# Attention kernel: row sums of a unit in one chunk of 32-column tiles, and the ends of rounds in another order

## The edit

All four row sums of a unit (two heads, two halves of the queries) are one chunk at the end of round 0 of the unit after, each in its own 32-column tile; `acc` gets a second buffer. Projections end rounds 0, 0, 1 and 2 in the order query, key, key, query; output projections end round 3. `c` has one buffer, loaded by halves. Weights are loaded and split a unit later, and v comes in two parts. The minimum over the two key halves is a reduction. Post-processing and values end other rounds.

```diff
-POST = {(0, 3): [("t", 0), ("t", 1)], (1, 1): [("b", 0), ("b", 1)],
...
+POST = {(1, 1): [("t", 0), ("t", 1)], (2, 1): [("b", 0), ("b", 1)], (2, 2): [("f1", 0), ("f1", 1)],
...
+VALUES = {(5, 3): (0, 2), (6, 0): (2, 3), (6, 1): (3, 6), (6, 2): (6, 8), (6, 3): (8, 10), (7, 0): (10, 11),
+          (7, 1): (11, 14), (7, 2): (14, 16)}
...
-        ones = sb("ones", [128, 64])
+        ones = sb("ones", [128, 32])
-        acc = sb("acc", [128, 2, 2, HALF])
+        acc = sb("acc", [128, 2, 2, 2, HALF])
-        c_all = sb("c_all", [128, 2, 2, SEQ])
+        c_all = sb("c_all", [128, 2, SEQ])
...
+            if n + 1 < UNITS:
+                out += [("proj", 4 * (n + 1) + o) for o in ((0, 1), (2,), (3,), ())[r]]
             if r == 0 and n:
-                out.append(("sum", 2 * n - 1))
-            if r == 2:
-                out.append(("sum", 2 * n))
-                if n:
-                    out += [("op", 2 * n - 2), ("op", 2 * n - 1)]
-            if r < 2 and n + 1 < UNITS:
-                out += [("proj", 4 * (n + 1) + 2 * r), ("proj", 4 * (n + 1) + 2 * r + 1)]
+                out.append(("sum", n - 1))
+            if r == 3 and n:
+                out += [("op", 2 * n - 2), ("op", 2 * n - 1)]
...
+            def spread_sums(m):
+                sp.wait_ge(sum_cp, m + 1)
+                for g in range(4):
+                    sp.dma_start(rc[32 * g:32 * g + 32, m % 2, :],
+                                 srow[32 * g:32 * g + 1, m % 2 * HALF:(m % 2 + 1) * HALF]).then_inc(rc_in, 16)
...
-            def sums(c, dst):
-                n, half = c // 2, c % 2
-                for h in range(2):
+            def sums(n, dst):
+                for g in range(4):
+                    h, half = g // 2, g % 2
                     pe.wait_ge(add_done[half][h], 7 * (n + 1))
-                    last = nc.tensor.matmul(dst[64 * h:64 * h + 64, :], ones[:, :], acc[:, half, h, :], start=True, stop=True)
+                    last = nc.tensor.matmul(dst[32 * g:32 * g + 32, :], ones[:, :], acc[:, n % 2, half, h, :],
+                                            start=True, stop=True, tile_position=(0, 32 * g))
                 last.then_inc(sum_mm, 1)
...
-                    nc.vector.tensor_tensor(m_hi[:, half, :, :], mx[:, half, :, :, 0], mx[:, half, :, :, 1],
-                                            ALU.min).then_inc(m_done, 1)
+                    nc.vector.tensor_reduce(m_hi[:, half, :, :], mx[:, half, :, :, :], AX, ALU.min).then_inc(m_done, 1)
...
                     if r == 1 and n:
-                        reciprocals(2 * n - 1)
-                    if r == 3:
-                        reciprocals(2 * n)
+                        reciprocals(n - 1)
...
-                    if n and r == 0:
-                        normalise(2 * n - 2)
-                    if n and r == 2:
-                        normalise(2 * n - 1)
+                    if n and r == 0 and n + 1 < UNITS:
+                        split_w(n + 1)
                     if r % 2 == 0:
                         first_sums(n, r, 0)
                         first_sums(n, r, 1)
+                        if n and r == 2:
+                            normalise(2 * n - 2)
+                            normalise(2 * n - 1)
```

More of the change, by code:

```diff
@@ L19 @@
 FIRST_MAX = 11
-POST = {(0, 3): [("t", 0), ("t", 1)], (1, 1): [("b", 0), ("b", 1)],
[L22 to L25, removed]
+POST = {(1, 1): [("t", 0), ("t", 1)], (2, 1): [("b", 0), ("b", 1)], (2, 2): [("f1", 0), ("f1", 1)],
+        (2, 3): [("f1", 2), ("f1", 3)], (3, 1): [("f1", 4), ("f1", 5), ("f1", 6)], (3, 2): [("f1", 7), ("f2", 0)],
+        (3, 3): [("f2", 1)], (4, 1): [("t", 2), ("t", 3)], (5, 1): [("b", 2), ("b", 3)]}
+VALUES = {(5, 3): (0, 2), (6, 0): (2, 3), (6, 1): (3, 6), (6, 2): (6, 8), (6, 3): (8, 10), (7, 0): (10, 11),
+          (7, 1): (11, 14), (7, 2): (14, 16)}
 M2, PV = 4, 5
@@ L57, in build @@
         c_dram = nc.dram_tensor("c_scratch", [LAYERS, HEADS, 3, SEQ], f32).ap()
-        rec_dram = nc.dram_tensor("reciprocal_scratch", [4, 2, HALF], f32).ap()
+        rec_dram = nc.dram_tensor("reciprocal_scratch", [4, 4, HALF], f32).ap()
         ident = sb("ident", [128, 128])
@@ L92, in build @@
         srow = sb("srow", [128, SEQ])
-        rc = sb("rc", [128, 2, 8])
-        rcp = sb("rcp", [128, 2, 8])
+        rc = sb("rc", [128, 2, 16])
+        rcp = sb("rcp", [128, 2, 16])
         rb = sb("rb", [128, 2, HALF])
@@ L114, in build @@
         rt3 = sb("rt3", [128, 16])
-        flat_acc = acc[:, :, :, :].rearrange("p a b n -> p (a b n)")
+        flat_acc = acc[:, 0, :, :, :].rearrange("p a b n -> p (a b n)")
+        spare = [acc[:, 1, i, :, :].rearrange("p b n -> p (b n)") for i in range(2)]
         flat_probs = probs[:, :, :, :].rearrange("p a b n -> p (a b n)")
@@ L137, in build @@
         cmp_b = gate_b[0][:, 1024:2048].rearrange("p (t e j) -> p t e j", t=16, e=EXPERTS)
-        du, c_w, c_r = c_all[:, 0, 0, :], (c_all[:, 1, 0, :], c_all[:, 0, 1, :]), c_all[:, 1, 1, :]
+        du, c_w, c_r = spare[0], (c_all[:, 0, :], c_all[:, 1, :]), spare[1]
         c_full = srow[0:HEADS, :]
@@ L181, in build @@
         hi_done, lo_done = sem("proj_hi_done"), sem("proj_lo_done")
-        v_in = [sem("v_slot_loaded0"), sem("v_slot_loaded1")]
+        v_in = [[sem(f"v_slot_loaded{i}{part}") for part in range(2)] for i in range(2)]
         split_chain = sem("w_hi_done")
@@ L235, in build @@
         H_END = 4 + 4 * LAST
-        TAIL = [(0, "sum", 2 * UNITS - 1), (1, "op", 2 * UNITS - 2), (2, "op", 2 * UNITS - 1), (3, "t", H_END),
+        TAIL = [(0, "sum", UNITS - 1), (1, "op", 2 * UNITS - 2), (2, "op", 2 * UNITS - 1), (3, "t", H_END),
                 (M2, "t", H_END + 1), (0, "b", H_END), (1, "f1", 8 * LAST), (2, "f1", 8 * LAST + 1),
@@ L306, in _, with load_c @@
                     store_c(e - 2)
-            def load_c(m):
+            def load_c(m, c):
                 l, p = m // (2 * PAIRS), m % PAIRS
-                need(sp, mx_red, 32 * (m - 1))
+                ks = slice(c * HALF, (c + 1) * HALF)
+                need(sp, mx_red, 32 * (m - 1) + 24 + 8 * c if m else 0)
                 for h in range(2):
-                    sp.dma_start(c_all[:, m % 2, h, :], c_dram[l, 2 * p + h, 0:1, :].broadcast_to([128, SEQ]))\
-                        .then_inc(c_in[m % 2], 16)
+                    sp.dma_start(c_all[:, h, ks], c_dram[l, 2 * p + h, 0:1, ks].broadcast_to([128, HALF])).then_inc(c_in[c], 16)
             def load_k_rows(m):
@@ L320, in load_k_rows, with load_v @@
                         .then_inc(k_row_in[m % 2], 16)
-            def load_v(m):
+            def load_v(m, part):
                 s, p = m // PAIRS, m % PAIRS
+                ts = slice(4 * part, 4 * part + 4)
                 need(sp, pv_done, 4 * (m - 1))
                 for i in range(2):
-                    sp.wait_ge(v_out[i], 64 * (s + 1))
-                sp.dma_start(v_slot[:, m % 2, :, :], v_dram[s % 2].rearrange(
-                    "t k (a n) -> k t a n", n=128)[:, :, p, :]).then_inc(v_in[m % 2], 16)
+                    sp.wait_ge(v_out[i], 64 * s + 32 * (part + 1))
+                sp.dma_start(v_slot[:, m % 2, ts, :], v_dram[s % 2].rearrange(
+                    "t k (a n) -> k t a n", n=128)[:, ts, p, :]).then_inc(v_in[m % 2][part], 16)
             def max_rows(m, half):
@@ L336, in max_rows, with spread_reciprocals @@
                                      allow_slow_non_contiguous=True).then_inc(m_row[half], 16)
-            def spread_sums(c):
-                half = c % 2
-                sp.wait_ge(sum_cp, c + 1)
-                for h in range(2):
[L342 to L350, removed]
-                for h in range(2):
-                    sp.dma_start(rb[64 * h:64 * h + 64, half, :],
-                                 rec_dram[c % 4, h:h + 1, :].broadcast_to([64, HALF])).then_inc(rb_in, 16)
+            def spread_sums(m):
[3 more added lines that the diff above has]
+                                 srow[32 * g:32 * g + 1, m % 2 * HALF:(m % 2 + 1) * HALF]).then_inc(rc_in, 16)
+            def spread_reciprocals(m):
+                sp.wait_ge(rc_done, m + 1)
+                sp.dma_start(rec_dram[m % 4].rearrange("g (k e) -> (g k) e", e=16), rcp[:, m % 2, :]).then_inc(rec_out, 16)
+                sp.wait_ge(rec_out, 16 * (m + 1))
+                need(sp, norm_done, 2 * m)
+                for h in range(2):
+                    sp.dma_start(rb[64 * h:64 * h + 64, :, :].rearrange("p a n -> p (a n)"),
+                                 rec_dram[m % 4, 2 * h:2 * h + 2, :].rearrange("a n -> (a n)").unsqueeze(0)
+                                 .broadcast_to([64, SEQ])).then_inc(rb_in, 16)
             def load_ffn(l):
@@ L380, in _ @@
             sp.wait_ge(ready0, 3)
-            load_c(0)
+            load_c(0, 0)
+            load_c(0, 1)
             load_w(1)
@@ L384, in _ @@
             load_k_rows(0)
-            load_w(2)
-            load_v(0)
+            load_v(0, 0)
+            load_v(0, 1)
```

(77 more changed lines are left out.)

## The program it belongs to

```python
for i in range(L):                       # 4 layers, 16 heads of 64, width 128, x is 2 x 1024 x 128
    q, k, val = split(h @ W_qkv[i])
    kr = (r @ W_r[i]).reshape(s_len, H, DH)
    AC = einsum('bqhd,bkhd->bhqk', q + u, k)
    BD = einsum('bqhd,khd->bhqk', q + v, kr)
    prob = softmax((AC + BD) * inv_sqrt_d, axis=-1)
    vec = einsum('bhqk,bkhd->bqhd', prob, val).reshape(b, s_len, H * DH)
    h = layer_norm(h + vec @ W_o[i], ln1_g[i], ln1_b[i])
    ff = relu(h @ W_ff1[i] + b_ff1[i]) @ W_ff2[i] + b_ff2[i]
    h = layer_norm(ff, ln2_g[i], ln2_b[i])
# then x + h * silu(mixture of 8 experts, top 2)
```

## Baseline

| | |
|---|---|
| median of three runs | 3620.19 us (3609.97 to 3628.22) |
| profiled execution | 3620.3 us, span 3618.5 us |
| mean granted TensorE clock | 0.979 |
| busy PE, DVE, ACT, POOL | 3328.0 (92%), 2600.6 (72%), 1717.7 (47%), 2175.9 us (60%) |
| chain that ended last | PE 77%, DVE 11%, issue 5%, ACT 4%, DMA 2%, POOL 0% |
| spread of a row sum (`rc<-srow`) | 256 issues, 1.8 us from issue to landing |
| `rb<-reciprocal_scratch` | 256 issues of 128 KB, 3.0 us |
| `srow<-sc` on ScalarE | 128 copies, 596 ns each |

### Its profile

How to read it: one execution, slowest core, us unless ns; L and a number is a source line. 1 busy time by engine, 2 the same in 40 slices (tenths; PEclk the granted TensorE clock), 3 DMA queues, 4 the chain that set the end, 5 groups by cost and what they waited for, 6 DMA issues and landing times.

```text
span 3618.5 us, 54341 instructions
## 1 busy us (share of the span) xinstructions
PE 3328.0 (92%) x18016; PEld 1832.0 (51%) x18016; DVE 2600.6 (72%) x6107; ACT 1717.7 (47%) x2183; POOL 2175.9 (60%) x1595
## 2 busy tenths in 40 slices
PE   5998999999999999999999999999999999999996
PEld 4774445444455445544454445544455445554443
DVE  6877776776767676776767767676767767676774
ACT  4774444444444444444454444444444444444443
POOL 3224766666566666666566655666666565666563
PEclk9999999999999999999999999999999999999998
DMA  2222112121222112212122112211122112221211
GB/s 91 85 87 83 47 52 91 46 56 44 60 75 58 44 52 71 70 50 52 41 88 55 52 36 73 76 48 46 44 93 54 46 46 73 65 64 44 52 34 36
DMA packets 348761, 215.37 MB, mean 60 GB/s; under 512 B 201081, under 2 KB 301561, under 8 KB 347449
## 3 DMA queue, kind: packets, MB, share of 16 engines
q1 hardware_dynamic: 338976, 177.29, 18.8%
q10 hardware_dynamic: 9504, 34.61, 2.4%
HBM read 173.68 MB, written 37.03 MB: 58 GB/s over the span
## 4 chain that ended last, share of the span: by engine, by line
PE 77%; DVE 11%; issue 5%; ACT 4%; DMA 2%; POOL 0%; SPq 0%; DVEq 0%; ACTq 0%; POOLq 0%
PE sc L562 24%; PE pv L576 23%; PE mxp L546 8%; PE sc L523 8%; DVE junk L995 4%; PE sc L593 3%; PE sc L584 3%; ACT q_hi L763 2%; DMA v_scratch<-st_val 2%; PE sc L600 2%; PE sc L607 1%; DVE q_lo L985 1%; DVE xtok L886 1%; DVE acc L1015 1%; PE sc L534 1%
## 5 line engine op out<-in xcount | busy, mean ns | idle before, releaser
L1142 POOL TENSOR_TENSOR acc<-acc,probs 128x512 f32<-128x512 f32 x1024 | 1459.3, 1431 | 598.2 <-ACT probs L812 503.4
L995 DVE CUSTOM_DVE_ANT_0 junk<-mxp,c_all 128x512 f32<-128x512 f32 x2048 | 1323.8, 684 | 485.9 <-PE mxp L546 481.3
L812 ACT ACTIVATE probs<-sc 128x1024 f32<-128x1024 f32 x1024 | 1043.9, 1026 | 670.6 <-PE sc L562 655.7
L576 PE MATMUL pv<-probs,v_slot 128*64 128x512 f32 x4096 | 935.4, 598 | 0.0
L1015 DVE TENSOR_TENSOR acc<-acc,probs 128x512 f32<-128x512 f32 x512 | 609.9, 1191 | 48.9 <-POOL acc L1135 14.9
L546 PE MATMUL mxp<-k_hi,q_hi 64*128 64x512 f32 x2048 | 491.0, 471 | 134.5 <-DVE mx L995 129.3
L576 PEld LDWEIGHTS pv<-probs,v_slot 128*64 128x64 f32 x4096 | 271.3, 136 | 531.8 <-issue 474.3
L1135 POOL TENSOR_TENSOR acc<-probs 128x512 f32<-128x512 f32 x256 | 323.9, 1287 | 335.7 <-ACT probs L812 335.6
L562 PE MATMUL sc<-q_hi,k_hi 64*128 64x512 f32 x2048 | 447.6, 426 | 41.8 <-ACT st_val L770 23.3
L562 PE MATMUL sc<-q_row,k_row 64*128 64x512 f32 x2048 | 422.2, 400 | 8.2 <-DMA q_row<-m_hi 8.1
L546 PEld LDWEIGHTS mxp<-k_hi,q_hi 64*128 64x128 f32 x2048 | 203.6, 189 | 440.8 <-issue 282.3
(11 more groups left out here) (179 smaller groups left out, 3497.1 us busy)
## 6 DMA issues: line engine op xcount, KB each, us to landing
c_all<-c_scratch SPq DMA_DIRECT2D x128, 512.0 KB, 6.0
v_scratch<-st_val ACTq DMA_DIRECT2D x64, 512.0 KB, 3.4
v_slot<-v_scratch SPq DMA_DIRECT2D x64, 512.0 KB, 4.7
rb<-reciprocal_scratch SPq DMA_DIRECT2D x256, 128.0 KB, 3.0
q_row<-m_hi SPq DMA_DIRECT2D x1024, 0.5 KB, 2.0
w_raw<-in_W_qkv SPq DMA_DIRECT2D x64, 128.0 KB, 2.8
hid<-route_scratch SPq DMA_DIRECT2D x8, 1024.0 KB, 6.8
w_raw<-in_W_r SPq DMA_DIRECT2D x64, 64.0 KB, 2.7
```

What stands on the lines that cost most here:

```text
L576: last = nc.tensor.matmul(pv[64 * h:64 * h + 64, :], v_slot[:, s, kt, 64 * h:64 * h + 64], probs[:, i, h, :], start=(kt == 0), stop=(kt == 7))
L812: nc.scalar.activation(probs[:, step % 4, :, :], sc[:, r:r + 2, :], ACT.Exp, scale=SCALE).then_inc(exp_done, 1)
L995: nc.vector.tensor_tensor_reduce(junk[:, (at + h) % 3, :], mxp[:, (at + h) % 3, :], c_all[:, s, h, c * HALF:(c + 1) * HALF], -1.0, 3.0e38, ...
L1142: nc.gpsimd.tensor_tensor(acc[:, half, h, :], acc[:, half, h, :], probs[:, i, h, :], ALU.add).then_inc(add_done[half][h], 1)
```

## Forecast, written ahead of the run

TensorE was taken to set the pace, through matmul work at round ends and its stops for VectorE: 3620 - 50 (row sums) - 20 (stops) + 25 (late sums) = 3575 us, with 3540 to 3618 us in 8 of 10 cases.

## Timing with the edit

New time over old: 1.0381, so slower.

The changed kernel takes 3757.6 us (median of four runs, 3755.25 to 3760.84), against 3620.97 us for the kernel before beside it: ratio 1.0381, 95% interval 1.0353 to 1.0408. It is slower by 137 us, where 45 us of gain were forecast.

The account below looks back on a forecast made before the run.

Parts of the forecast that it names:

- One chunk for four row sums instead of two chunks saves 50 to 61 us: Row sums at round ends: four 32-column tiles side by side cost about 0.96 us, saving 61 us, counted as 50.
- the 10 us that were kept back for weight loads: Row-sum chunk on TensorE: weight loads not fitting behind the tiles may keep back some 10 us of the 61.
- The stops after the projections fall by 20 us in all: TensorE's stops after round ends: moving projections and row sums gains 20 us in all, a new stop included.
- The two stops in round 1: TensorE's stops of 0.90 and 0.88 us after round 0's end should shrink, as VectorE's low halves finish sooner.
- a stop of 0.9 us a unit: End of round 2: the projection now there gives TensorE a new stop of some 0.9 us a unit.
- VectorE halts for the late sums, 25 us of it on TensorE: VectorE's reciprocals: sums arrive late, VectorE stands still 1 to 1.5 us; 0.4 us a unit on TensorE, 25 us.
- a way to a slower kernel, about 3640 us: Row sums and reciprocals: no overlap beyond two tiles, halt passes whole to TensorE, 0.6 us net a unit; slower given 0.09.

## Afterwards

### Why the prediction was wrong

The main cause of the loss is the second half of the row `c`. TensorE makes maximum pairs, two matmuls each, four in each of the four rounds of a unit (a pair of heads), and VectorE reduces their products together with `c`; TensorE waits for that before later pairs. The change loads it into a single buffer, and its load stands in SyncE's queue behind the eight stores of the row maxima, the store of the reciprocals of the row sums, the wait for that store and their broadcasts. In the changed kernel VectorE waits 179.8 us in 62 units for it, which it did not do before, and TensorE stops behind VectorE, 163.2 us in 61 stops. With that one load ahead of the eight row stores, and nothing else altered, the kernel took 3603.3 us instead of 3757.6 us: 154 us, more than the whole loss of 137 us. With it between the row stores and the reciprocals the kernel took 3604.5 us, so taking the reciprocals' round trip out of its way is enough.

- **No term for c.** The prediction let the time move with the matmul work at the ends of rounds and with VectorE's stops after it, and priced the row sums, the projections and the spread of the sums; `c` by halves is in the change but got no price. This is the step that failed. With two buffers the load went out some 17 us before its first use and landed 8.7 us ahead of it (medians; 4.3 us at least), with no stop for it anywhere in the trace before. With one buffer, the earliest issue is after the last reduction on that half. In one unit of the changed kernel the buffer was free at 501.1 us, the load was issued at 512.1 us and VectorE wanted it at 512.7 us. The issue is behind a wait on something else: "any semaphore wait happens on the issuing sequencer before dispatch", as the Trainium skill says in DMA: Bandwidth & Descriptors, section "Anatomy of one DMA — SWDGE (gpsimd) path", of DMAs from GpSimd's queue. The trace agrees for SyncE's queue: nothing was issued between 509.03 us, the end of the store's issue, and 510.95 us.
- **One chunk for four row sums instead of two chunks saves 50 to 61 us: right for the chunk, not for TensorE's busy time.** Four 32-column tiles hold TensorE for 0.99 us, two chunks of two held it for 2 x 0.96 us, which makes 60 us over 64 units; the 10 us that were kept back for weight loads had no row behind them, and 0.03 us a unit is what shows. But busy time hardly fell, as the point on the clock tells.
- **The stops after the projections fall by 20 us in all: wrong in sign.** The two stops in round 1 did go, from 89.2 us over all units to 1.1 us, and the minimum over the key halves, as a reduction, takes 0.17 us in the mean where it took 0.57. But the work that left round 1 stops TensorE elsewhere: with `c` early there are still 184.7 us of stops on VectorE, against 129.3 us before. 81.1 us of them are at the second pair of round 3. The projection that now ends round 2 was priced at a stop of 0.9 us a unit, 58 us over all, and netted away; it is 0.90 us where it stands alone, but 71 of the 81.1 us are in the units whose round 2 also has VectorE take layer-norm statistics or split off the low half of h, part of which moved there (2.9 to 3.6 us a stop as a rule). 75.2 us are at the second pair of round 0, after layer norms and output projections that now share the end of round 3. This other work was not looked at. Giving one of the two norms its own round brought the time from 3603.3 to 3577.9 us; that this is near the 3575 us forecast for the change as it stood is no support for it.
- **VectorE halts for the late sums, 25 us of it on TensorE: the halt right, its price too high.** The halt is 77.9 us over 64 reciprocals, 1.2 us each, inside the 1 to 1.5 us that were forecast. On TensorE it shows as 12.9 us of stops at the fourth pair of round 1. With `c` early the halt is still there (81.0 us) and the kernel is faster than before. With the reciprocals moved past the next reductions instead the kernel got slower (3778.4 us), because `c` then waited longer still (216.3 us).
- **The granted clock was left out.** The 60 us that the row sums save are nowhere in the busy time of TensorE: 3334.0 us after, 3328.0 us before. Other matmuls took some 66 us more. Part of that is the clock, whose mean was 0.955 instead of 0.979: after a stop of 4.71 us the granted clock was 0.50 (1.2 GHz, the lower of its two levels), and a row of scores took 0.63 us instead of some 0.42 us, until 2.5 us later. In the main loop (from 270 us on) TensorE was busy at that level for 124 us before, 206 us in the changed kernel and 160 us with `c` early. Rows of scores start 0.43 us apart there (518.97 and 519.40 us) instead of 0.23 (513.02 and 513.25 us), so that about half of the difference is lost: an estimate, from these rows, of 41 us in the changed kernel and 18 us with `c` early. In both, that leaves some 25 us of the 60 that the clock does not explain; with `c` early the first matmuls of the projections are busy for 121.1 instead of 114.5 us and the output projections for 132.7 instead of 128.2 us, and the rest stays open. With `c` early TensorE's idle time is that of before (289.7 against 290.5 us), and 15.9 us of busy time are all that is gained. That many short stops became fewer, longer ones fits the lower clock; it was not tried by itself. The Trainium skill, in TensorE: Matmul & The Clock Gate, section "HAM oscillation — how this bites in real kernels", tells of waits for DMAs between groups of matmuls that send the clock to half, so that the next group starts slow; the 0.63 us rows agree, here after a wait for VectorE.

The prediction also named a way to a slower kernel, about 3640 us: sums that do not overlap beyond two tiles, and a halt of VectorE that passes whole to TensorE. It is not what happened: four sums took 0.99 us where two took 0.96 us, and of 77.9 us of halt 12.9 us show as stops of TensorE.

What the parts do to each other is shown only in part. `c` by halves alone, put into the kernel before, costs 70 us (3687.6 against 3617.2 us) with a wait of 69.0 us for `c`; in the changed kernel the wait is 179.8 us, and moving the load takes 154 us away. There `c` is later by some 1.7 us a unit against its use (medians), which is the 111 us between the two waits. Later reciprocals make it longer still (216.3 us), so the late row sums may be part of the price of `c`; how the difference divides between the later sums and the four spreads ahead of the load stays open.

### What to carry to other kernels

When a change drops a second buffer, write down for the load into the single one three times: when the buffer comes free, what stands ahead of the load in its queue, and when the consumer wants it. A queue that waits between its issues puts every transfer behind it on the schedule of that wait; a load with a deadline goes ahead of a round trip with none. And count, for work that moves, what else stands on the engine at the place where it lands, not only what it leaves.

### What was not expected of the hardware

Two 128x128 norm groups of the same shape, in the changed kernel, took 6.32 us (from 797.08 us) and 1.11 us (from 805.60 us) in one stretch of VectorE. GpSimd was splitting weights from 798.39 to 805.35 us, so that it was done before the second:

```profile
798.39 2.51 POOL L1108 TENSOR_TENSOR wv_hi<-wv_raw,zeros 128x512 fp32r<-128x512 f32 x2
...
804.35 1.00 POOL L1101 TENSOR_TENSOR w_lo<-w_raw,w_hi 128x384 fp32r<-128x384 f32 x1
```

Over the whole kernel that line of VectorE went from 430 to 589 ns each. Its instructions split cleanly: in the changed kernel the 42 that overlap one of GpSimd's took 1193 ns in the mean, the 102 that overlap none 340 ns, 347 at most; before the change 21 overlapped. The minimum over the key halves shows the same and a way out: as an operation on two tensors it took 1067 ns beside GpSimd and 167 ns otherwise, as a reduction of one tensor 171 ns in both cases. No run took the splits away, so what the first norm would take there without them is read from this split alone.
